# Two heads of 512 keys, instead of one head of 1024, in each score slot of an attention kernel

**Profiler page.** One profiled execution on the slowest core, in us unless ns is written; L12 is line 12 of the kernel. 1 busy time (PEld: TensorE's weight loads), 2 busy tenths in 40 slices (PEclk: granted clock), 3 DMA queues, 4 the chain that ended last, 5 costly groups with the idle time before them and its releaser, 6 DMA issues.

```text
span 1703.5 us, 32919 instructions; the slowest of 8 cores (1683.7 to 1703.5 us)
## 1 busy us (share of the span) xinstructions
PE 1299.4 (76%) x9753; PEld 625.0 (37%) x9872; DVE 1106.6 (65%) x2210; ACT 997.1 (59%) x1581; POOL 660.6 (39%) x713
## 2 busy tenths in 40 slices
PE   3587787488857786775888688886888688888886
PEld 2343343234423443332343333443344344333332
DVE  4567785488548754554876576666877575567873
ACT  4885674466546765454665465665766465455652
POOL 1034366766756353043132314343554355200000
PEclk9687898698867678887999899997998778988999
DMA  8278899988787679754776966788889886766762
GB/s 236 57 141 137 148 154 142 155 140 150 134 134 171 137 138 123 138 112 102 156 137 138 164 130 139 128 161 140 142 151 152 129 149 120 143 134 132 159 151 76
DMA packets 637067, 237.74 MB, mean 140 GB/s; under 512 B 610656, under 2 KB 618848, under 8 KB 636896
## 3 DMA queue, kind: packets, MB, share of 16 engines
q1 hardware_dynamic: 608496, 161.62, 56.2%
q0 software_dynamic: 28400, 74.02, 19.5%
HBM read 65.69 MB, written 16.78 MB: 48 GB/s over the span
## 4 chain that ended last, share of the span: by engine, by line
PE 38%; DMA 14%; DVE 14%; issue 13%; POOL 9%; ACT 8%; SPq 3%; DVEq 0%; ACTq 0%; POOLq 0%; another core or an unknown queue 0%
PE gb L676 9%; PE sc L656 7%; DVE mnS L819 6%; DMA ptS<-pS 6%; PE gb L744 5%; PE gb L730 5%; PE gb L718 4%; DMA wS<-wg 4%; ACT pS L984 4%; PE gb L687 3%; DMA xr<-x 2%; DVE lnS L880 2%; SPq L618 2%; PE sc L664 1%; POOL stg L1118 1%
## 5 line engine op out<-in xcount | busy, mean ns | idle before, releaser
L984 ACT ACTIVATE pS<-sc,mnS 128x1024 bf16<-128x1024 f32 (+7 forms) x768 | 649.4, 866 | 477.3 <-DVE mnS L819 183.6
L819 DVE TENSOR_REDUCE mnS<-sc 128x1 f32<-128x1024 f32 (+7 forms) x640 | 628.2, 993 | 218.6 <-PE sc L664 114.8
L656 PE MATMUL sc<-kS,qS 64*128 64x512 bf16 (+3 forms) x1280 | 370.4, 377 | 82.2 <-ACT pS L984 80.5
L676 PE MATMUL gb<-xT,wS 128*128 128x512 bf16 x957 | 277.1, 439 | 103.1 <-DMA wS<-wg 60.6
L1111 POOL TENSOR_TENSOR eoT<-eoF,s 128x512 f32<-128x512 f32 x60 | 69.4, 1157 | 447.6 <-ACT eoF L1009 446.4
L718 PE MATMUL gb<-vS,ptS 128*128 128x65 bf16 x4352 | 186.7, 201 | 61.5 <-DMA ptS<-pS 35.0
L718 PEld LDWEIGHTS gb<-vS,ptS 128*128 128x128 bf16 x4352 | 162.9, 102 | 134.7 <-issue 134.5
L676 PEld LDWEIGHTS gb<-xT,wS 128*128 128x128 bf16 x1024 | 105.8, 110 | 231.2 <-issue 164.8
L656 PEld LDWEIGHTS sc<-kS,qS 64*128 64x128 bf16 x1280 | 79.2, 95 | 252.7 <-issue 226.8
L744 PE MATMUL gb<-wtS,x2T 128*128 128x512 bf16 x488 | 128.9, 408 | 36.4 <-ACT x2T L1042 32.9
L1200 POOL DMA_DIRECT2D y<-xr x32 | 17.7, 552 | 348.4 <-DVE xr L906 348.4
(11 more groups left out here) (77 smaller groups left out, 1443.0 us busy)
## 6 DMA issues: line engine op xcount, KB each, us to landing
xr<-x POOLq DMA_DIRECT2D x48, 512.0 KB, 5.4
y<-xr POOLq DMA_DIRECT2D x32, 512.0 KB, 3.3
wS<-wg POOLq DMA_DIRECT2D x64, 192.0 KB, 10.5
qS<-stg POOLq DMA_DIRECT2D x64, 128.0 KB, 3.1
kS<-stg POOLq DMA_DIRECT2D x60, 128.0 KB, 3.2
xr<-x SPq DMA_DIRECT2D x11, 512.0 KB, 7.1
ptS<-pS SPq DMA_TRANSPOSE x352, 4.3
ptS<-x SPq DMA_DIRECT2D x5, 512.0 KB, 13.4
```

The lines of the kernel that those rows point to most:

```text
L656: mm = e.matmul(sc[0:128, o + c0:o + c0 + cw], q3[r0:r0 + 64, tt // 4, h // 2, 128 * (tt % 4):128 * (tt % 4) + 128], k3[r0:r0 + 64, (4 * s ...
L676: mm = e.matmul(bank[0:128, 0:SPW], w3[:, c, c0:c0 + 128], xT3[:, c, SPW * sp:SPW * sp + SPW], start=(c == 0), stop=(c == 7))
L819: e.tensor_reduce(m[:, i:i + 1], sc[0:128, slot(sl):slot(sl) + w], AX.X, ALU.min).then_inc(s_min, 1)
L984: e.activation(out=pS[k % NP].ap()[:, at:at + w], in_=sc[0:128, slot(sl) + col:slot(sl) + col + w], func=AF.Exp, scale=-1.0, bias=m[:, mc: ...
```

**Timings so far.**

| | before |
|---|---|
| time, median of 3 runs | 1696.96 us (1694.0 to 1707.04) |
| profiled execution: time | 1705.04 us |
| profiled execution: span of the slowest core | 1703.5 us (cores 1683.7 to 1703.5) |
| mean granted TensorE clock, all cores | 0.859 to 0.868 |
| PE busy | 1299.4 us (76%) |
| DVE busy | 1106.6 us (65%) |
| ACT busy | 997.1 us (59%) |
| POOL busy | 660.6 us (39%) |
| DMA ptS<-pS, median from issue to landing | 4.3 us |

**Computes.**

```python
scores = jnp.einsum('bhtd,bhsd->bhts', q, k) / jnp.sqrt(jnp.float32(Dh))
causal = jnp.tril(jnp.ones((t, t), dtype=bool))[None, None]
scores = jnp.where(causal, scores, -jnp.inf)
probs = jax.nn.softmax(scores, axis=-1)
out = jnp.einsum('bhts,bhsd->bhtd', probs, v)
out = out.transpose(0, 2, 1, 3).reshape(b, t, d)
return out @ w_out.T + b_out
```

**Change tried.** In long blocks the two beats of a pair of heads no longer hold one head each. Both slots of a beat hold 512 keys of both heads: the even beat keys 0 to 1023, the odd beat the rest, without a second slot where none is left (tt 8 to 11). The heads of a pair have their q and k in partitions 0 to 63 and 64 to 127. One reduction takes the minima of both heads of a slot; a further small one joins them over the slots of a beat (and, in the odd beat, with those of the even beat). Exponentials use the joined minima, so those of the first slot are placed in the beat's second half and those of the second slot in the next beat's first half, one instruction per head and slot. The factor now belongs to the even beat's keys. In core of the diff:

```diff
 def _slot_parts(beat, i):
...
-    return [(h0, 0, 1024, 0)] if i == 0 else [(h0, 1024, nk - 1024, 0)]
+    k0 = 1024 * (h0 % 2) + SPW * i
+    w = min(SPW, nk - k0)
+    first = h0 - h0 % 2
+    return [(first + n, k0, w, SPW * n) for n in range(2)] if w > 0 else []
...
             def minimum(k, i):
...
-                if nh == 1 and i == 1:
-                    e.wait_ge(s_min, sl + 1)
-                    e.tensor_reduce(m[:, 2:3], m[:, 0:2], AX.X, ALU.min).then_inc(s_m, 1)
+                if nh == 1 and parts[0][1] + w == min(128 * (tt + 1), 1024 * (h0 % 2 + 1)):
+
+                    o = 4 * (h0 % 2)
+                    end = 6 * (h0 % 2) + 2 * i + 2
+                    e.wait_ge(s_min, NSL[sl])
+                    if h0 % 2:
+                        e.wait_ge(s_m, JM[k] - 1)
+                    to = 10 if h0 % 2 else 4
+                    e.tensor_reduce(m[:, to:to + 2],
+                                    m[:, o:end].rearrange("p (s h) -> p h s", h=2),
+                                    AX.X, ALU.min).then_inc(s_m, 1)
...
             def exponentials(k, i):
...
-                if nh == 1 and i == 1:
+                if nh == 1:
                     e.wait_ge(s_m, JM[k])
                 else:
-                    e.wait_ge(s_min, sl + 1)
+                    e.wait_ge(s_min, NSL[sl])
...
             for k in range(P.K0, P.K1):
                 for half in range(2):
                     between(k, half, True)
-                    if 0 <= k < N:
-                        exponentials(k, half)
+
+                    if half == 0 and 0 < k <= N and beats[k - 1][4] == 1:
+                        exponentials(k - 1, 1)
+                    if 0 <= k < N and (half == 1 or beats[k][4] > 1):
+                        exponentials(k, 0 if beats[k][4] == 1 else half)
                     between(k, half, False)
```

More of the change, by code:

```diff
@@ L85, in _slot_parts, with _place, _columns @@
         return [(h0 + i, 0, nk, 0)]
-    return [(h0, 0, 1024, 0)] if i == 0 else [(h0, 1024, nk - 1024, 0)]
+    k0 = 1024 * (h0 % 2) + SPW * i
+    w = min(SPW, nk - k0)
+    first = h0 - h0 % 2
+    return [(first + n, k0, w, SPW * n) for n in range(2)] if w > 0 else []
+def _place(beat, i):
+    return sum(p[2] for p in _slot_parts(beat, 0)) if i else 0
+def _columns(beat):
+    return sum(p[2] for i in range(2) for p in _slot_parts(beat, i))
 NPRE = NX + NPT
@@ L120, in __init__ @@
         self.SLOT, self.PREV = [], []
-        ne = nj = at = 0
+        self.NSL = []
+        ne = nj = at = ns = 0
         user = [-1] * 6
@@ L129, in __init__ @@
                 self.EXP.append(ne)
+                ns += len(parts) > 0
+                self.NSL.append(ns)
+                if not parts:
+                    self.SLOT.append(None)
+                    self.PREV.append(-1)
+                    continue
                 need = -(-(parts[-1][3] + parts[-1][2]) // SPW)
@@ L253, in place @@
             b, g, tt, h0, nh = bt
-            cols = 128 * (tt + 1) * nh
-            span.append(max(2.3, cols / 960 + 0.3 + 0.9, cols / 1200 + 0.19 * nh + 0.9))
+            cols = _columns(bt)
+            span.append(max(2.3, cols / 960 + 0.3 + 0.9,
+                            cols / 1200 + 0.19 * (4 if nh == 1 else nh) + 0.9))
         tick = [0.0]
@@ L531, in released, with minima @@
             return kinds[key[0]], nth[key]
+        NSL = P.NSL
+        def minima(k):
+            c = 8 * (k % 4) if beats[k][4] > 1 else 16 * (k // 2 % 2)
+            return mn.ap()[:, c:c + (8 if beats[k][4] > 1 else 16)]
         def slot(sl):
@@ L613, in _ @@
                     b, g, tt, h0, nh = beats[k]
-                    w = 128 * (tt + 1) * nh
+                    w = _columns(beats[k])
                     e.wait_ge(s_exp, EXP[2 * k + 1])
@@ L647, in scores @@
                 parts = _slot_parts(beats[k], i)
-                diag = nh > 1 or i == 1
+                diag = parts[0][1] + parts[0][2] == 128 * (tt + 1)
                 for h, k0, w, col in parts:
@@ L706, in values @@
                 s = 4 * b + g
-                heads = [(q, h0 + i, (tt + 1) * i) for i in range(nh)]
-                if nh == 1:
-                    heads = [(q - 1, h0 - 1, 0), (q, h0, 0)]
+                two = nh == 1
                 e.wait_ge(s_ve, nth["V", s, tt // 4, 1])
-                for kq in sorted({kq for kq, _, _ in heads}):
+                for kq in (q - 1, q) if two else (q,):
                     e.wait_ge(s_pt[kq % NPT], 16 * (kq // NPT + 1))
-                for n, (kq, h, c0) in enumerate(heads):
+                for n in range(2 if two else nh):
+                    h = h0 - 1 + n if two else h0 + n
                     for c in range(tt + 1):
-                        two = nh == 1
                         o = 65 * (2 * n + c // 8 if two else n)
+                        kq, at = q, 128 * ((tt + 1) * n + c)
+                        if two:
+                            kq = q - 1 + c // 8
+                            i = c // 4 % 2
+                            w = _slot_parts(beats[kq], i)[n][2]
+                            at = _place(beats[kq], i) + w * n + 128 * (c % 4)
                         mm = e.matmul(bank[0:128, o:o + 65],
-                                      ptS[kq % NPT].ap()[:, 128 * (c0 + c):128 * (c0 + c) + 128],
+                                      ptS[kq % NPT].ap()[:, at:at + 128],
                                       v4[:, (4 * s + c // 4) % KR, c % 4, h, :],
@@ L782, in _ @@
                 for half in range(2):
-                    if 0 <= k < N:
+                    if 0 <= k < N and _slot_parts(beats[k], half):
                         scores(k, half)
@@ L807, in minimum @@
                 sl = 2 * k + i
-                m = mn.ap()[:, 8 * (k % 4):8 * (k % 4) + 8]
-                e.wait_ge(s_s, sl + 1)
+                m = minima(k)
                 parts = _slot_parts(beats[k], i)
+                e.wait_ge(s_s, NSL[sl])
+                w = parts[0][2]
                 if len(parts) == 2:
-                    w = parts[0][2]
                     src = sc[0:128, slot(sl):slot(sl) + 1024].rearrange(
                         "p (h f) -> p h f", h=2)[:, :, 0:w]
-                    e.tensor_reduce(m[:, 2 * i:2 * i + 2], src, AX.X, ALU.min
-                                    ).then_inc(s_min, 1)
+                    o = 2 * i if nh == 4 else 6 * (h0 % 2) + 2 * i
+                    e.tensor_reduce(m[:, o:o + 2], src, AX.X, ALU.min).then_inc(s_min, 1)
                 else:
-                    w = parts[0][2]
                     e.tensor_reduce(m[:, i:i + 1], sc[0:128, slot(sl):slot(sl) + w],
                                     AX.X, ALU.min).then_inc(s_min, 1)
-                if nh == 1 and i == 1:
-                    e.wait_ge(s_min, sl + 1)
-                    e.tensor_reduce(m[:, 2:3], m[:, 0:2], AX.X, ALU.min).then_inc(s_m, 1)
+                if nh == 1 and parts[0][1] + w == min(128 * (tt + 1), 1024 * (h0 % 2 + 1)):
[8 more added lines that the diff above has]
+                                    AX.X, ALU.min).then_inc(s_m, 1)
             def divide(key):
@@ L972, in exponentials @@
                 sl = 2 * k + i
-                m = mn.ap()[:, 8 * (k % 4):8 * (k % 4) + 8]
+                m = minima(k)
                 if i == 0 and k >= NP:
                     e.wait_ge(s_pt[(k - NP) % NPT], 16 * ((k - NP) // NPT + 1))
-                if nh == 1 and i == 1:
+                if nh == 1:
                     e.wait_ge(s_m, JM[k])
                 else:
-                    e.wait_ge(s_min, sl + 1)
-                for h, k0, w, col in _slot_parts(beats[k], i):
-                    at = k0 + (h - h0) * 128 * (tt + 1)
-                    mc = 2 * i if nh == 1 else h - h0
+                    e.wait_ge(s_min, NSL[sl])
+                at = _place(beats[k], i)
+                for n, (h, k0, w, col) in enumerate(_slot_parts(beats[k], i)):
+                    mc = (10 if h0 % 2 else 4) + n if nh == 1 else h - h0
                     e.activation(out=pS[k % NP].ap()[:, at:at + w],
@@ L987, in exponentials @@
                                  ).then_inc(s_exp, 1)
[L988 to L991, removed]
+                    at += w
+                if nh == 1 and i == 1 and h0 % 2:
+                    for n in range(2):
+                        f = fac.ap()[:, (k - 1 + n) % 16:(k - 1 + n) % 16 + 1]
+                        e.activation(out=f, in_=m[:, 4 + n:5 + n], func=AF.Exp, scale=-1.0,
+                                     bias=m[:, 10 + n:11 + n]).then_inc(s_fac, 1)
             def projected(key):
@@ L1130, in send @@
                     if s > 0:
-                        e.wait_ge(s_s, 2 * P.last[(s - 1) // 4, (s - 1) % 4, 4 * sp + 3] + 2)
+                        e.wait_ge(s_s, NSL[2 * P.last[(s - 1) // 4, (s - 1) % 4, 4 * sp + 3] + 1])
                 else:
@@ L1135, in send @@
                     if old >= 0:
-                        e.wait_ge(s_s, 2 * P.last[old // 4, old % 4, TT - 1] + 2)
```

(1 more changed line is left out.)

**After the run.** New time over old: 1.033, so slower.

The changed kernel takes 1755.03 us (median, 1746.93 to 1771.95) where the kernel before takes 1701.81 us: a ratio of 1.033, with a 95% interval of 1.0239 to 1.042. It is slower, and outside the range of the prediction. The profiled execution took 1755.0 us; the span of its slowest core is 1753.4 us. All ratios in this text leave disturbed executions out, while the medians hold all of them; where the two differ, the ratio counts.

A forecast was written before the change was run, and what follows sets the result against it. TensorE was taken as the bound in the long blocks; 27 us less and 10 us more gave 17 us, plus a few us for earlier fills, about 24 us gained. Forecast 1673 us, range 1635 to 1715 us.

The forecast's parts named there:

- The wait for the second slot's minimum: Long beats: first slot's exponentials wait for the second slot's minimum; 0.3 us lost in each of 256 would end at 1725 us.
- Two heads' score matmuls overlap: Long blocks: 320 full pairs save 0.21 us each, 67 us; 128 narrower ones some 17 us; 84 of 370 us.
- TensorE is the bound: Long blocks: TensorE busy 76%, holding 38% of the last-ending chain; score matmuls' 119 us there, scaled by 84/370, give 27 us less.
- 100 us more on ScalarE cost 10 us: Long blocks: 384 exponential splits at 0.26 us add 100 us; the chain's 68 us, scaled by 100/649, gives 10 us more.
- VectorE keeps about the same work: VectorE, busy 65% of the span in long blocks, was to keep about the same work.
- the 24 us gained: Whole kernel: 17 us gained as a lower estimate, plus a few us because fills behind the scores start sooner on packed TensorE.
- the forecast's 1.376: ScalarE: two 512-wide exponentials take 1.376 us against 1.115 us for one 1024-wide, so each split costs 0.26 us.
- scaled each group by its share of the chain that ended last: Chain shares: score matmuls 7% (119 us), exponentials 4% (68 us), scaled to 27 us less and 10 us more.

**Why the prediction was wrong.**

It said 1673 us, faster; the kernel takes 1755 us, 3.3% longer. The main cause is that a first slot's exponentials wait for the second slot's minimum, while only three slots of scores exist. Shown by one edit: with each slot's own minima as the bias, and everything else of the change left as it is, the ratio to the kernel before goes from 1.033 (1.0239 to 1.042) to 0.9824 (0.9754 to 0.9895), 5.1% of the time before, some 86 us. The other way round, this wait and the late place put into the kernel before, with one head per slot, made it 3.9% slower.

The runs also form a ladder from the kernel before to the change, one edit a step after the first rung (in per cent of the time before; every rung but the last leaves out a part of the result). Two heads in a slot, with score matmuls that do not overlap, one exponential for both heads and each slot's own minima: 1.0012. The overlap: 0.9925, a gain of 0.9%. Two exponentials a slot instead of one: 1.0036, a loss of 1.1%. Exponentials half a beat later: 0.9824, a gain of 2.1%. The wait for the second slot's minimum: 1.033, a loss of 5.1%. In another order the steps have other sizes (with the wait in place, the second exponential cost 2.3%).

The points of the prediction:

- *Two heads' score matmuls overlap, 0.21 us for a full pair, 84 us off TensorE.* Right. The score matmuls went from 370.4 to 271.3 us, somewhat more than forecast. The Trainium skill, "TensorE: Matmul & The Clock Gate", Part 3, says that small matmuls in different row groups run at the same time; the trace agrees: two of 64x512 on two heads take 0.39 us together, two on one head 0.60.
- *TensorE is the bound, and of that some 27 us reach the end.* Right in kind, too large in size. With the overlap taken away, from a kernel that had no wait for a second minimum, 92 us more on TensorE made the time only 0.9% longer, some 15 us (5 to 25); longer waits before the scores took back 34 us of what the overlap saves, and what else closes the beats was not separated.
- *100 us more on ScalarE cost 10 us, since the engine has slack.* Mis-sized. The durations add up as forecast (1152 x 668 ns against 768 x 866 ns, 104 us more), but neighbouring exponentials overlap (two of 512 columns took 1.27 us in a row, not the forecast's 1.376), and busy time rose by only 41 us (649.4 to 690.5). Even so it cost more than 10 us: one exponential over both heads made the changed kernel 2.3% faster, some 39 us, and 1.1%, some 19 us, where no second minimum was waited for. So the slack of an engine that is busy 59% of the span did not hold inside a beat, where others wait for its result.
- *The wait for the second slot's minimum, named as the strongest way to a slower kernel, at 0.3 us a long beat and 1725 us.* This is the step that failed: it was named and then left out of the sum, so at nothing. With that wait alone taken out of the change, the time fell by 5.1%, some 86 us, 0.34 us for each of the 256 long beats, and on core 3 TensorE's waits for exponentials before scores fell from 239.9 to 174.9 us. So 0.3 us was nearly the right price. The end that the prediction gave it was added up wrongly: 256 times 0.3 us is 77 us, and with the 24 us gained that makes 1750 us, not 1725. That 1750 lies so near the measured 1755 is luck in part: the overlap brought less than forecast, the second exponential cost more, and the half-beat delay gained some 36 us of which the prediction does not speak.
- *VectorE keeps about the same work.* Right: it was busy 1106.6 us before and 1110.5 us after.

TensorE's waits for exponentials before scores grew by 167.3 us in all (80.5 to 247.8), and not all of that is this wait: without it they are still 174.9 us, in a kernel that is faster than the one before. A part is room that shorter score matmuls leave: the overlap by itself raised these waits from 76.3 to 106.9 us while it gained 0.9%.

Why it was missed: the prediction scaled each group by its share of the chain that ended last, and that chain was that of the kernel before, where the first slot's exponentials followed that slot's minimum. A change that adds an edge to the dependencies makes a new chain, and no share of the old one holds its price.

A part of what the wait costs is the clock. On core 3 the same matmuls kept TensorE busy 1216.1 us in the change, at a mean granted clock of 0.860, and 1197.7 us with each slot's own minima, also half a beat late, at 0.868. Of the 73.7 us between these two spans (1734.5 and 1660.8), 18.4 are thus longer busy time and 55.3 idle time; the ratio of the two clocks would make about 11 of the 18.4. Against the kernel before, the clock of core 3 is no part of the loss (0.859 there).

The half-beat delay in ScalarE's order, which the change brought along, gained 2.1% once the exponentials waited for their own slot alone (1.0036 in the own half, 0.9824 half a beat later). What it does together with the wait for the second slot was not tried by itself.

What stays open: with each slot's own minima a head's keys have four parts with a minimum each instead of two, and the kernels that ran so leave out the correction between them. What that would cost on VectorE and in PSUM was not tried, so a kernel at 0.98 that computes the reference is not shown. Nor is it shown by which path the half-beat delay gains: TensorE's waits before scores rose with it, from 136.6 to 174.9 us.

**What to carry to other kernels.**

Where a ring of few buffers couples three engines, count for each buffer what must happen between its filling and its release, before and after the change; a consumer that comes to wait for the neighbouring buffer keeps its own taken for longer, here at 5% of the time, while 92 us of work taken off the busiest engine bought 0.9%. "Later in the order" and "waits for more" are two different changes: here the first alone gained 2.1%, and the second cost 5.1%. Idle time before a group is not the price of what it waits for: the edit that takes the wait out is. And a risk that one can name is to be put into the sum, by the durations of its pieces from the rows.

**What was not expected of the hardware.**

A long idle stretch of TensorE was followed by matmuls at half the clock. In the changed kernel TensorE stood 7.14 us before a score group; the timeline of PE shows the next linear-layer group, and the one after it:

```profile
1009.93 0.40 PE L687 MATMUL sc<-kS,qS 64*128 64x256 bf16 x2 [7.14 <-ACT pS L1026]
...
1012.00 3.60 PE L779 MATMUL gb<-wtS,x2T 128*128 128x512 bf16 x8
...
1016.45 1.90 PE L779 MATMUL gb<-wtS,x2T 128*128 128x512 bf16 x8
```

Eight matmuls took 3.60 us and then 1.90 us. The windows of the idle stretch and of these two groups (length, PE busy, granted clock, DMA share and GB/s):

```profile
1002.80:1009.90 7.10, 0.00 (x0) 0.73 1.11 157
1012.00:1015.60 3.60, 3.60 (x13) 0.50 1.16 207
1016.45:1018.35 1.90, 1.90 (x11) 1.00 1.22 124
```

The mean granted clock was 0.73 while TensorE stood, then 0.50 in the first group, 1.2 GHz, and 1.00 in the second, 2.4 GHz. In this place the wait of 7.14 us was followed by 1.70 us more in one group; that it caused them is read from the order alone. In the kernel before with both exponentials of a long beat waiting for the joined minimum, half a beat later, TensorE's busy time on core 3 rose with the same matmuls from 1318.2 to 1362.2 us, at a mean granted clock of 0.843 instead of 0.859.
